# A vision layer on one core: the value products moved directly behind the scores, and two VectorE steps swapped

### What is the reference?

```python
h = tok(x, w, b)                          # (128, 196, 128)
xg = layernorm(h).reshape(b, p, 8, 16)
q, k, v = (einsum('bphc,hec->bhpe', xg, w) for w in (wq, wk, wv))
attn = softmax(einsum('bhie,bhje->bhij', q, k) * 64 ** -0.5)
out = einsum('bhij,bhje->bhie', attn, v)  # heads joined, then @ wo
h = h + relu(batchnorm(out @ wo))         # statistics over all images
h = h + ffn(layernorm(h))
```

### Which lines change?

On VectorE, the two `tensor_scalar` that make `qf` (the normalised queries of image t+3) stand ahead of the copy of the shift into `mT` (image t+1). On TensorE, `weigh(behind, 2)` and `weigh(behind, 3)` move from the end of quarter 0 to directly behind its scores, and `weigh(t, 0)` and `weigh(t, 1)` from the end of quarter 2 to directly behind its scores.

```diff
@@ VectorE, period
                         a = t.plus(1)
-                        if v == 0 and a.exists():
-                            dve.wait_ge(m_turned, a.total(1, 1))
-                            if a.after(1):
-                                dve.wait_ge(shift_put[(a.place + 3) % RING], a.plus(-1).turn(RING, 16))
-                            nc.vector.tensor_copy(mT[:, :], P_MIX[0:HEADS, 0:TOK])\
-                                .then_inc(mT_ready, 1)
                         a = t.plus(3)
                         if v == 0 and a.exists():
...
                                 nc.vector.tensor_scalar(qf[a.place % 2][:, it, :],
                                                         P_TOK[0:HALF, 256 + E * it:256 + E * it + E],
                                                         rs1[:, it:it + 1], None, ALU.mult).then_inc(qf_ready, 1)
+                        a = t.plus(1)
+                        if v == 0 and a.exists():
+                            dve.wait_ge(m_turned, a.total(1, 1))
+                            if a.after(1):
+                                dve.wait_ge(shift_put[(a.place + 3) % RING], a.plus(-1).turn(RING, 16))
+                            nc.vector.tensor_copy(mT[:, :], P_MIX[0:HEADS, 0:TOK])\
+                                .then_inc(mT_ready, 1)
@@ TensorE, period
                     both_scores(t, 0)
+                    if behind.exists():
+                        weigh(behind, 2)
+                        weigh(behind, 3)
                     if shifted.exists():
                         turn_shift(shifted)
                     if fresh.exists():
                         embed(fresh, 0, 1)
-                    if behind.exists():
-                        weigh(behind, 2)
-                        weigh(behind, 3)
...
                     both_scores(t, 2)
+                    if t.exists():
+                        weigh(t, 0)
+                        weigh(t, 1)
                     if behind.exists():
                         turn_normed(behind)
...
                         turn_stack(qst, 1, q_turned)
-                    if t.exists():
-                        weigh(t, 0)
-                        weigh(t, 1)
```

More of the change, by code:

```diff
@@ L511, in period @@
                             max_unit(a, 2 * v + 1)
-                        a = t.plus(1)
-                        if v == 0 and a.exists():
-                            dve.wait_ge(m_turned, a.total(1, 1))
-                            if a.after(1):
-                                dve.wait_ge(shift_put[(a.place + 3) % RING], a.plus(-1).turn(RING, 16))
-                            nc.vector.tensor_copy(mT[:, :], P_MIX[0:HEADS, 0:TOK])\
-                                .then_inc(mT_ready, 1)
                         a = t.plus(3)
```

### What does the profiler show before the change?

The page is one execution under the profiler, slowest core; times in us unless marked ns, Lnnn a source line. Parts: engine busy times, 40 slices in busy tenths (PEclk is TensorE's granted clock), DMA queues, the critical chain, the costliest instruction groups (busy, mean ns, idle before and its releaser), DMA issues. The chain is left out here.

```text
span 1584.8 us, 55697 instructions
## 1 busy us (share of the span) xinstructions
PE 1452.9 (92%) x16430; PEld 1158.7 (73%) x16430; DVE 1169.8 (74%) x3477; ACT 1173.7 (74%) x2882; POOL 999.1 (63%) x1619
## 2 busy tenths in 40 slices
PE   4799999999999999999999999999999847777777
PEld 3677777777777777777777777777777626566665
DVE  1477777777777777777777777777777748888886
ACT  0477888877888878888878888877888737776775
POOL 4666666666666666666666666666666237777774
PEclk7899999999999999999999999999999968999998
DMA  7766666666666666666666666667665013333332
GB/s 160 146 129 144 135 135 139 138 138 141 135 136 139 139 139 140 136 135 139 138 140 141 135 135 139 138 139 141 135 136 108 15 36 83 91 93 95 96 91 68
DMA packets 257687, 195.53 MB, mean 123 GB/s; under 512 B 25520, under 2 KB 257328, under 8 KB 257648
## 3 DMA queue, kind: packets, MB, share of 16 engines
q1 hardware_dynamic: 257648, 195.05, 58.7%
HBM read 91.39 MB, written 25.69 MB: 74 GB/s over the span
## 5 line engine op out<-in xcount | busy, mean ns | idle before, releaser
L501 DVE TENSOR_REDUCE rmax<-bank 98x2 f32<-98x392 f32 x1024 | 529.9, 559 | 157.4 <-PE bank L643 149.2
L394 ACT ACTIVATE probs<-two_banks 98x392 f32<-98x392 f32 x1024 | 478.8, 494 | 93.3 <-PE two_banks L651 93.2
L316 POOL COPY xcol<-xin 96x392 f32<-96x392 f32 x512 | 426.5, 862 | 18.5 <-DMA xin<-in_x 11.3
L686 PE MATMUL bank<-xstep,w_embed 128*128 128x196 f32 x1536 | 366.9, 348 | 11.5 <-DMA xstep<-xcol 9.3
L643 PEld LDWEIGHTS bank<-kT,qT 64*98 64x98 f32 x2048 | 222.5, 160 | 128.5 <-issue 80.0
L643 PE MATMUL bank<-kT,qT 64*98 64x196 f32 x2048 | 309.1, 269 | 7.6 <-ACT probs L394 3.1
L651 PE MATMUL two_banks<-qT,kT 64*98 64x196 f32 x2048 | 302.3, 271 | 1.4 <-ACT probs L394 1.2
L686 PEld LDWEIGHTS bank<-xstep,w_embed 128*128 128x128 f32 x1536 | 250.6, 193 | 18.7 <-issue 8.7
L625 PE MATMUL bank<-probs,vpad 98*32 98x196 f32 x4096 | 223.1, 335 | 0.0
L651 PEld LDWEIGHTS two_banks<-qT,kT 64*98 64x98 f32 x2048 | 212.5, 160 | 3.9 <-ACT probs L394 2.5
L325 POOL TENSOR_TENSOR kst<-xn,kst 98x256 fp32r<-98x256 f32 x128 | 94.0, 735 | 133.1 <-ACT kst L382 133.1
(11 more groups left out here) (102 smaller groups left out, 2693.9 us busy)
## 6 DMA issues: line engine op xcount, KB each, us to landing
xin<-in_x SPq DMA_DIRECT2D x384, 196.0 KB, 3.4
xstep<-xcol SPq DMA_DIRECT2D x768, 98.0 KB, 2.8
h_spill<-hT SPq DMA_DIRECT2D x128, 98.0 KB, 1.8
hin<-h_spill SPq DMA_DIRECT2D x64, 196.0 KB, 2.7
out<-fin SPq DMA_DIRECT2D x64, 196.0 KB
qT<-mT SPq DMA_DIRECT2D x128, 6.1 KB
oT<-in_L_tok_w SPq DMA_DIRECT2D x1, 384.0 KB, 3.2
oT<-in_L_attn_wo SPq DMA_DIRECT2D x1, 256.0 KB, 3.0
```

What stands on the lines that cost most here:

```text
L316: pool.tensor_copy(xcol[a.place % 2][:, per * j:per * j + per, :], columns[:, per * j:per * j + per, :]).then_inc(gathered, 1)
L394: nc.scalar.activation(probs[u // 2][:, e::2, :], P_SC[e][0:HALF, 0:2 * TOK], ACT.Exp)\
L501: nc.vector.reduce_max(rmax[a.place % 2][:, it, first:first + 2], P_MAX[u % 2][0:HALF, 0:2 * TOK].rearrange("p (q j) -> p q j", q=2), AX.X)\
L686: i = nc.tensor.matmul(P_EMB[:, 0:TOK].rearrange("p (f i) -> p f i", f=SPLIT), w_embed[:, step, :], xstep[a.place % 2][:, c, :, col:col + ...
```

### How fast was the old version?

| | |
|---|---|
| median of 3 runs | 1588.08 us |
| profiled execution, its own time | 1586.55 us |
| its span | 1584.8 us |
| TensorE busy (PE) | 1452.9 us, 92% |
| VectorE busy (DVE) | 1169.8 us, 74% |
| ScalarE busy (ACT) | 1173.7 us, 74% |
| GpSimd busy (POOL) | 999.1 us, 63% |
| mean granted TensorE clock | 0.977 |

### Faster or slower?

Change in run time: +4.4%.

The changed kernel takes 1657.28 us (median of 4 runs, 1655.57 to 1659.75) against 1587.71 us for the kernel before beside it: 69.6 us more, a ratio of 1.0443 with a 95% interval of 1.0423 to 1.0462. The profiled execution took 1655.94 us with a span of 1654.2 us.

The account below looks back on a forecast made before the run. TensorE, busy 199.81 of 200 us, was the limit, with a chain through the token products almost as long; 0.80 us less slack left about 0.45 us per image, 56 us added to 1588; predicted 1642 us, range 1592 to 1668.

Parts of the forecast that it names:

- a second chain: Loop over images: quarter-1 scores, token products, statistics, root, xn, kst, exponentials, next quarter-1 scores; almost as long as TensorE's work, 9.53 us.
- Groups 2 and 3 moved inside quarter 0: TensorE, quarter 0: same sum up to the quarter-1 scores; only spares ScalarE 0.23 us before ysb, off the chain.
- the VectorE swap: VectorE: delays mT by the two qf steps, but mT is awaited only behind the quarter-1 scores.
- Groups 0 and 1 put 0.80 us into the chain: TensorE, ahead of the token products: one value block moved there makes them 0.8 us later in the chain.
- the slack is 0.27 us ahead of xn: Root ready at 642.38, taken by VectorE at 642.65: 0.27 us spare, plus an estimated 0.05 to 0.1 us ahead of kst.
- 0.45 us of each image remains: Idle TensorE ahead of the quarter-1 scores, about 0.45 us per image; period about 9.95 us, 56 us over about 125 images.
- The sum ends with the steady loop: Forecast total counted only the longer period in the loop over images: 56 us over about 125 images, added to 1588.
- The strongest way to the other side: ScalarE and VectorE absorb later tokens; groups skip 0.23 us idle weight loading; half saved gives about 1574 us; faster: chance 0.12.

### Why the time rose by 69.6 us, and what of the forecast held

The main cause: the value groups 0 and 1 of an image were moved ahead of the token products (those from which the layer statistics and the queries are made), and so the token products end 0.75 us later after the scores of quarter 1 (4.72 us before, 645.00 to 649.72; 5.47 after, 645.09 to 650.56). They lie on the longest dependency loop of the kernel, which had only 0.27 us of slack; 0.48 us remain. The loop runs: scores of quarter 1, TensorE's work up to the token products, layer statistics on VectorE, reciprocal root on GpSimd, the normalised tokens xn on VectorE, their copy kst and two exponentials on ScalarE, scores of quarter 1 of the next image. The period rose by these 0.48 us, from 9.51 to 9.99 us, and the steady part of the loop over images by 58.8 us. With these groups alone put back, the rest of the change kept, the kernel took 1584.2 us (ratio to the kernel before 0.9985, 0.9958 to 1.0012), so their place is all of the loss. With the order left changed and one GpSimd instruction of 0.19 us (the addition of epsilon to the variance) left out of that loop, it took 1615.7 us, 41.6 us less. About 10 of the 69.6 us lie elsewhere: 1.3 in the filling of the pipeline, and 8.8 at the end of the first block, where TensorE's granted clock fell.

The forecast was 1642 us, in a range of 1592 to 1668; the time came to 1657.28 us.

- *TensorE is the limit, and a second chain, through the token products and back to the scores, is almost as long.* Right. TensorE was busy for 199.81 of 200 us before, and for 189.16 after: the chain took over as soon as it grew.
- *Groups 2 and 3 moved inside quarter 0, and the VectorE swap, cost nothing.* Right: with only these two kept the kernel took 1584.2 us against 1588.5.
- *Groups 0 and 1 put 0.80 us into the chain; the slack is 0.27 us ahead of xn and an estimated 0.05 to 0.1 us more; 0.45 us of each image remains, 56 us in all.* The mechanism is right, and the remainder was 0.48 us, but two of its terms were off and nearly made up for each other. The token products came 0.75 us later, not 0.80. And the slack was 0.27 us in all: from the token products' end to the quarter-1 scores the kernel before took 4.78 us (640.22 to 645.00) and the changed one, with the chain unbroken, 4.51 (640.58 to 645.09). The gap of 0.27 us between root and xn was read as slack as a whole, and 0.08 us of it was none: from the start of the root to the start of xn it took 0.98 us before and still 0.79 us (mean of 28 images) when xn waited only for the root. From xn to kst it took 0.87 us before and 0.78 after, so 0.09 us was slack there, as estimated. The sum itself, 56 us on 1588, gives 1644 and not 1642.
- *The sum ends with the steady loop.* This left out both ends of the block. When the last images ran out, the granted clock of TensorE fell in the profiled execution: in the 44 us from the last embedding its mean was 0.75, that is, part of them at 1.2 GHz, where the kernel before held 2.4 GHz throughout. That stretch grew from 35.9 to 44.7 us; the filling added 1.3 us. These 10 us are most of the miss of 15 us. What made the clock fall is not settled: with the groups directly ahead of the token products TensorE idles as much in the loop, but the same stretch takes 35.6 us at full clock; and some executions of the kernel before, too, ran 9 us longer at a lower mean clock.
- *The strongest way to the other side: the later tokens are absorbed, and the groups save an idle stretch of weight loading.* Only the 0.27 us of slack were absorbed, and TensorE saved nothing: from the scores of quarter 2 to those of quarter 3 it takes 3.30 us after (647.48 to 650.78) and 3.32 us before.

What the forecast did not see, and what the changed kernel hides under the first loop, is a second one. The groups also stand ahead of the second turn of the queries. Its copy on ScalarE then ends only after the scores of quarter 3; the output projection writes the bank which that copy reads, so it waits, and the last embedding steps, their copy hT on ScalarE, kst and the exponentials stand behind it. In the changed kernel kst still waits 0.23 us for xn after hT, so this loop is not the last to arrive. With the groups put directly behind the token products, so that only the query turn is late, the kernel still took 1627.7 us; with the projection moved behind the embedding there, and hT ahead of the copy of the projection, 1601.7 us. Putting the token products first again thus gave back only 29.6 of the 69.6 us, and about 10 of these at the end of the block (35.0 us from the last embedding to the last scores, at full clock, against 44.7).

Of those 1601.7 us about 13 us over the kernel before remain with TensorE full (199.09 of 200 us). The value products run as four column tiles of 32, and they begin later behind the full-width token products than the query turns do: 0.75 us from start to start against 0.57 us. The Trainium skill, "TensorEngine Tiling (Array Packing)", Key Properties, says that changing the tiling mode, not just the tile, drains TensorE. The trace agrees as far as these two distances go; no run here changed the tiling alone, so this part is read from the traces and not shown by an experiment.

### What carries over to other kernels?

In this software pipeline an engine that was 99.9% busy did not make the order of its work free: moving a block past another added nearly its full length, 0.75 of 0.80 us, to the dependency loop that passes through the overtaken block. Before such a move, follow each overtaken result through the other engines until it comes back to the full engine, and subtract the slack along the way; here 0.75 less 0.27 gives the 0.48 us by which the period grew. A gap between two instructions is not all slack: part of it can be the hand-over that stays (0.08 of 0.27 us here). Do it for every overtaken block, and not only for the first: the wait behind the second query turn, too, was worth 26 us once the tokens were back in place. And compare the loop and the ends of a block apart: a difference of 13 us between two orders was 22 us in the loop and 9 us the other way at the end.

### What did the runs show of the hardware?

TensorE's granted clock fell at the end of the block in the changed kernel, between 1306 and 1312 us of the span, without a long standstill in front: ahead of the scores at 1304.39 its matmuls paused for 0.79 us, and over the 4 us from 1302 they were busy for 3.11. The products stretched at once: the 16 value products took 1.53 us at 1307.30, where they take 0.87 us in the loop. From 1315 to 1325 us the clock was at 1.00 again, and from 1335 us on at 0.50. Here are the two rows, and the clock over these stretches of the changed kernel:

```profile
1304.39 0.30 PE L643 MATMUL bank<-kT,qT 64*98 64x196 f32 x1 [0.79 <-ACT probs L394]
...
1307.30 1.53 PE L625 MATMUL bank<-probs,vpad 98*32 98x196 f32 x16
```

```profile
1302.00:1306.00 4.00, 3.11 (x43) 2.15 (x42) 3.82 (x11) 3.58 (x9) 1.75 (x5) 1.00 0.08 27
...
1308.00:1312.00 4.00, 3.93 (x30) 3.09 (x24) 0.55 (x3) 1.38 (x4) 0.00 (x0) 0.50 0.00 0
```

In the profiled executions of five of the seven kernels the clock stayed at 0.97 to 1.00 until the last scores, and the stretch from the last embedding to them took 35.0 to 35.9 us; in those of the changed kernel (44.7 us) and of the one with a GpSimd instruction less (40.3 us; 0.53 from 1295 to 1305 us) it fell earlier. It need not be the kernel that decides: of 21 executions of the kernel before that ran beside the experiments, 16 took 1585.0 to 1589.9 us at a mean granted clock of 0.974 to 0.979, and 5 took 1596.1 to 1598.8 us at 0.963 to 0.968. All four of the changed kernel had 0.965 to 0.969. Where the clock fell in the 5 no trace shows, and what tells the executions apart was not tried.
